# Projection slots in three of four steps, split queries by parity, and idle matmuls in an attention and GRU kernel

## The edit

Shares go to the steps of a block whose number is not 3 modulo 4; y is transposed in steps 3, 7, 11 and 15 of a chunk. VectorE waits for a chunk's projected n behind the first transpositions of the step and not ahead of them. The split queries hi, mid and lo have two buffers, by the parity of the group, with semaphores by parity. `keep_busy(n)` issues n matmuls on a tile of zeros, whose sums nobody reads, at four places early in attention.

```diff
-Y_LAG = 4
+Y_AT = [KF * k + KF - 1 for k in range(KF)]
+SLOTS = [at for at in range(BLOCK) if at % KF != KF - 1]
-            FILL_AT[BLOCK * (n - 1) + KF * at + f] = (len(SHARES), f)
+            FILL_AT[BLOCK * (n - 1) + SLOTS[KF * at + f]] = (len(SHARES), f)
...
+        self.side, self.turn = n % 2, n // 2
...
-    q_hi = sb("q_hi", [P, T], BF16)
-    q_mid = sb("q_mid", [P, T], BF16)
-    q_lo = sb("q_lo", [P, T], BF16)
+    q_hi, q_mid, q_lo = ([sb(f"q_{part}_{i}", [P, T], BF16) for i in range(2)] for part in ("hi", "mid", "lo"))
...
-        wait(eng, stacked2, STACKED2 * G.n)
-        wait(eng, stacked1, STACKED1 * G.n)
-        eng.tensor_copy(q_hi[:, :], q_live[:, :]).then_inc(hi_made, 1)
+        hi, mid = q_hi[G.side], q_mid[G.side]
+        wait(eng, stacked2[G.side], STACKED2 * G.turn)
+        wait(eng, stacked1[G.side], STACKED1 * G.turn)
+        eng.tensor_copy(hi[:, :], q_live[:, :]).then_inc(hi_made, 1)
...
+                if projected.n > 1:
+                    pool.wait_ge(stacked1[side], STACKED1 * projected.turn)
+                    pool.wait_ge(stacked2[side], STACKED2 * projected.turn)
+                pool.tensor_tensor(q_lo[side][:, :], q_live[:, :], q_mid[side][:, :], ALU.subtract).then_inc(lo_made, 1)
...
+        def keep_busy(count):
+            for _ in range(count):
+                pe.matmul(final[:, :], idle[:, 0:P], idle[:, :], start=True, stop=True)
...
                 pe.matmul(bank[:, :], keys1[G.third][:, h, times(i)], qrys1[G.third][:, h, :],
                           start=True, stop=True).then_inc(peek_done, 1)
+                if G.n == 0:
+                    keep_busy(1)
...
             if i == 0 and h == 0:
+                if G.n == 0:
+                    keep_busy(12)
                 pe.wait_ge(max_in, PLACED * (G.n + 1))
-                pe.wait_ge(stacked2, STACKED2 * (G.n + 1))
+                pe.wait_ge(stacked2[G.side], STACKED2 * (G.turn + 1))
...
-        for _ in range(WARM_UP):
-            pe.matmul(final[:, :], idle[:, 0:P], idle[:, :], start=True, stop=True)
+        keep_busy(WARM_UP)
...
                     project(early)
+                    keep_busy(6)
                     if early.n == 0:
                         pe.wait_ge(const_in, 32)
                     turn_values(early)
+                keep_busy(14)
...
-            if t > CH and t % CH == Y_LAG + KF:
+            if t > CH and t % CH == Y_AT[-1] + 2:
                 copy_y(t // CH - 1)
...
-            if t % CH == 0 and t > 0:
-                dve.wait_ge(gi_made, shares_until("n", t // CH))
             dve.wait_ge(r_done, t + 1)
             turn_r(t, 0)
             turn_n_and_z(t, 0)
             if t == 0:
                 dve.wait_ge(gi_made, RZ_SHARES + PC)
+            elif t % CH == 0:
+                dve.wait_ge(gi_made, shares_until("n", t // CH))
...
-            if t > CH and Y_LAG <= t % CH < Y_LAG + KF:
-                turn_y(t // CH - 1, t % CH - Y_LAG)
+            if t > CH and t % CH in Y_AT:
+                turn_y(t // CH - 1, Y_AT.index(t % CH))
```

More of the change, by code:

```diff
@@ L181, in attention @@
     hi_made, rest_made, mid_made, lo_made = sem("hi_made"), sem("rest_made"), sem("mid_made"), sem("lo_made")
-    stacked1, stacked2 = sem("stacked1"), sem("stacked2")
+    stacked1, stacked2 = ([sem(f"stacked{n}_{i}") for i in range(2)] for n in (1, 2))
     v_turned, v_copied = sem("v_turned"), sem("v_copied")
@@ L210, in split @@
         eng.wait_ge(q_masked, G.n + 1)
-        wait(eng, stacked2, STACKED2 * G.n)
-        wait(eng, stacked1, STACKED1 * G.n)
-        eng.tensor_copy(q_hi[:, :], q_live[:, :]).then_inc(hi_made, 1)
+        hi, mid = q_hi[G.side], q_mid[G.side]
+        wait(eng, stacked2[G.side], STACKED2 * G.turn)
+        wait(eng, stacked1[G.side], STACKED1 * G.turn)
+        eng.tensor_copy(hi[:, :], q_live[:, :]).then_inc(hi_made, 1)
         eng.wait_ge(hi_made, G.n + 1)
-        eng.tensor_tensor(q_live[:, :], q_live[:, :], q_hi[:, :], ALU.subtract).then_inc(rest_made, 1)
+        eng.tensor_tensor(q_live[:, :], q_live[:, :], hi[:, :], ALU.subtract).then_inc(rest_made, 1)
         eng.wait_ge(rest_made, G.n + 1)
-        eng.tensor_copy(q_mid[:, :], q_live[:, :]).then_inc(mid_made, 1)
+        eng.tensor_copy(mid[:, :], q_live[:, :]).then_inc(mid_made, 1)
     @block.sync
@@ L234, in stack @@
             for buffers, quarter in places:
-                sp.dma_start(buffers[G.third][DK * quarter:DK * quarter + DK, :, :], part[:, :]).then_inc(done, 16)
+                sp.dma_start(buffers[G.third][DK * quarter:DK * quarter + DK, :, :],
+                             part[G.side][:, :]).then_inc(done[G.side], 16)
         def stack_first(G):
@@ L256, in stack_second @@
                              row[G.batch:G.batch + 1, :].rearrange("o (h t) -> o h t", h=1)
-                             .to_broadcast([1, HG, T])).then_inc(stacked2, 16)
+                             .to_broadcast([1, HG, T])).then_inc(stacked2[G.side], 16)
         def place_max(G):
@@ L309, in _ @@
                 pool.wait_ge(mid_made, projected.n + 1)
-                pool.tensor_tensor(q_lo[:, :], q_live[:, :], q_mid[:, :], ALU.subtract).then_inc(lo_made, 1)
+                side = projected.side
+                if projected.n > 1:
+                    pool.wait_ge(stacked1[side], STACKED1 * projected.turn)
+                    pool.wait_ge(stacked2[side], STACKED2 * projected.turn)
+                pool.tensor_tensor(q_lo[side][:, :], q_live[:, :], q_mid[side][:, :], ALU.subtract).then_inc(lo_made, 1)
             if G.exists:
@@ L466, in peeks @@
             if first == 0 and last > 0:
-                pe.wait_ge(stacked1, STACKED1 * (G.n + 1))
+                pe.wait_ge(stacked1[G.side], STACKED1 * (G.turn + 1))
             for s in range(first, last):
```

## The program it belongs to

```python
# L0: attention over 512 positions, 8 heads of 32; queries, keys and values are the same q
q = xt @ Wq.T
scores = scale * einsum('bhqd,bhkd->bhqk', qh, qh)
logits = (scores * cmask + (1 - cmask) * NEG) * rmask
out = (softmax(logits) @ qh) @ Wo.T
x = x + out.transpose(0, 2, 1)                # (16, 256, 512)
# L1: a GRU over 256 steps of 512 features, from h = cond
gi = x_t @ W_ih + b_ih
gh = h @ W_hh + b_hh
r, z = sigmoid(i_r + h_r), sigmoid(i_z + h_z)
n = tanh(i_n + r * h_n)
h = (1 - z) * n + z * h
x = x + all h
```

## The kernel as it stood

| | before |
|---|---|
| median of 3 runs (lowest to highest) | 920.15 us (915.87 to 920.22) |
| the profiled execution | 927.88 us |
| its span, slowest core (core 6) | 924.6 us |
| spans of the 8 cores | 911.4 to 924.6 us |
| mean granted TensorE clock, cores 0 to 3 / 4 to 7 (median) | 0.986 / 0.970 |
| PE busy | 878.8 us (95%) |
| DVE / ACT / POOL busy | 56% / 48% / 21% |
| chain that ended last | PE 74%, DVE 8%, ACT 3% |

### Its profile

One profiled execution on the slowest core, in us unless ns is written; L12 is line 12 of the kernel. 1 busy time (PEld: TensorE's weight loads), 2 busy tenths in 40 slices (PEclk: granted clock), 3 DMA queues, 4 the chain that ended last, 5 costly groups with the idle time before them and its releaser, 6 DMA issues.

```text
span 924.6 us, 59480 instructions; the slowest of 8 cores (911.4 to 924.6 us)
## 1 busy us (share of the span) xinstructions
PE 878.8 (95%) x26591; PEld 699.4 (76%) x26598; DVE 513.3 (56%) x2672; ACT 445.3 (48%) x2439; POOL 195.4 (21%) x612
## 2 busy tenths in 40 slices
PE   6698999999999999999999999999999999999997
PEld 2222378888888888888888888888888888788776
DVE  3658447555555555555555555555555555555554
ACT  1245545455454545455554454454454454444544
POOL 3477721111111121111111111111111211111111
PEclk8799999999999999999999999999998999999999
DMA  7785300000000000000000000000000000000000
GB/s 128 124 189 156 109 11 9 9 5 13 5 13 4 14 5 24 5 13 5 13 4 13 4 5 24 5 13 4 13 4 13 5 25 5 12 5 10 8 5 14
DMA packets 13922, 24.25 MB, mean 26 GB/s; under 512 B 1858, under 2 KB 10722, under 8 KB 13668
## 3 DMA queue, kind: packets, MB, share of 16 engines
q1 hardware_dynamic: 13668, 20.46, 9.8%
HBM read 9.91 MB, written 1.05 MB: 12 GB/s over the span
## 4 chain that ended last, share of the span: by engine, by line
PE 74%; DVE 8%; ACT 3%; issue 1%
PE zn_sums L963 40%; PE r_sums L963 29%; PE gi_sum L938 3%; DVE n_pairs L886 2%; DVE turned L881 2%; ACT z_triples L843 2%; DVE states L900 2%; PE gi_sum L944 1%; ACT h_triples L846 1%; DVE turned_z L888 1%; PE y_turned L956 0%; ACT L827 0%; ACT y_rows L820 0%; DVE y L722 0%; ACT r_sums L811 0%
## 5 line engine op out<-in xcount | busy, mean ns | idle before, releaser
L963 PE MATMUL zn_sums<-whh,states 128*2 128x128 f32 x16384 | 561.8, 277 | 1.0 <-issue 0.3
L963 PEld LDWEIGHTS zn_sums<-whh,states 128*2 128x2 f32 x16384 | 420.8, 86 | 45.2 <-DVE states L900 3.9
L963 PE MATMUL r_sums<-whh,states 128*2 128x128 f32 x8192 | 326.4, 276 | 17.8 <-DVE states L900 15.6
L963 PEld LDWEIGHTS r_sums<-whh,states 128*2 128x2 f32 x8192 | 197.2, 86 | 82.4 <-DVE states L900 70.1
L769 POOL COPY h_triples<-states 128x4 f32<-128x4 f32 x512 | 96.8, 189 | 670.6 <-DVE states L900 670.6
L881 DVE STREAM_TRANSPOSE turned<-r_sums 128x64 f32<-128x64 f32 x256 | 67.9, 265 | 256.3 <-PE r_sums L963 256.3
L838 ACT ACTIVATE turned<-turned 128x4 f32<-128x4 f32 x256 | 40.4, 158 | 283.6 <-DVE turned L881 283.6
L843 ACT ACTIVATE z_triples<-turned_z 128x4 f32<-128x4 f32 x512 | 106.4, 208 | 111.7 <-DVE turned_z L888 111.4
L886 DVE STREAM_TRANSPOSE n_pairs<-zn_sums 128x64 f32<-128x64 f32 x512 | 155.0, 303 | 7.1 <-PE zn_sums L963 3.5
L900 DVE TENSOR_TENSOR_SCAN states<-z_triples,h_triples 128x12 f32<-128x12 f32 x512 | 93.4, 182 | 88.9 <-ACT h_triples L846 62.6
L888 DVE STREAM_TRANSPOSE turned_z<-zn_sums 128x64 f32<-128x64 f32 x512 | 106.1, 207 | 0.0
(11 more groups left out here) (91 smaller groups left out, 420.7 us busy)
## 6 DMA issues: line engine op xcount, KB each, us to landing
wih<-in_wih SPq DMA_DIRECT2D x4, 768.0 KB, 7.2
whh<-in_whh SPq DMA_DIRECT2D x4, 768.0 KB, 8.0
keys<-q_hi SPq DMA_DIRECT2D x12, 128.0 KB, 3.5
qrys<-q_hi SPq DMA_DIRECT2D x12, 128.0 KB, 3.6
even_seeds<-seed_rows SPq DMA_DIRECT2D x16, 96.0 KB
odd_seeds<-seed_rows SPq DMA_DIRECT2D x16, 96.0 KB
x_proj<-in_x SPq DMA_DIRECT2D x4, 256.0 KB, 3.4
keys<-q_mid SPq DMA_DIRECT2D x8, 128.0 KB, 4.3
```

The source lines that it names most:

```text
L963: mm = pe.matmul(bank[DK * j:DK * j + B, 0:PAIR], states[:, t, k // PC, :, k % PC, 2], whh[:, k, j, at:at + PAIR], start=False, stop=(k == ...
```

## Expected

In the recurrence TensorE and the chain of one step were taken as almost even, at 3.00 us a step. Gains of 2.5 (y) + 2 + 1 (clock) = 5.5 us turn 920.15 into 914.6 us, range 908 to 919.

## Measured

Run time went down by 0.8%.

The changed kernel takes 911.81 us in the median, against 919.15 us for the kernel before in the same comparison: a ratio of 0.992, with a 95% interval of 0.9896 to 0.9944, so 7.3 us or 0.8% faster. Executions in which the cores of one die ran at a lower clock than the others are left out of every ratio, and of one experiment (the double buffers alone) too few were left to give one.

The account below looks back on a forecast made before the run.

Parts of the forecast that it names:

- The transposition of y: Recurrence: twelve steps with y behind a share take 3.21 us; in free steps y costs close to nothing, gaining 2.5 us.
- The spread of the shares: Recurrence: a share fits TensorE's 0.19 us wait, so moving shares to three of every four steps is worth nothing by itself.
- The double buffers: Start: group 1's split queries no longer wait for group 0's stacking; neither 19.32 nor 33.33 us is behind that wait.
- The idle matmuls: Start: they raise TensorE's clock from 0.50 in 34 to 38 us; 2 us there, 1 us more for following stretches.
- The way to the other side: Start: some 42 low-clock idle matmuls push TensorE past 19.32 us, adding 10 us, about 925 us; chance of slower 0.07.

## Afterwards

### Why the prediction was right or wrong

The time was forecast at 914.6 us, in 908 to 919, and is 911.8 us; the direction and the range hold, but one of the steps was wrong and the size of another, and that the sum came near is in part luck.

**Main cause.** The change gains at two places. The recurrence begins 3.35 us earlier (124.06 against 127.41 us, the mean over the cores of two profiled executions; 2.5 to 2.8 us against two other executions with the start of before). The main part of that is that VectorE's split of the q of group 2, the third of attention's four groups, into its three bf16 parts no longer waits for the DMAs that stack the parts of group 1: with the double buffers alone the recurrence began 2.0 to 2.8 us earlier, and with idle matmuls on top of them 0.2 to 0.9 us earlier still. And the twelve steps in which y is transposed behind a share of the input projection no longer stretch, which is 3.04 us by the steps of the trace before; by time, y moved alone gave 1.3 us, with an interval from 0 to 2.5. By the traces the two together are 6.4 us in the mean of the cores, and the slowest core's time fell by 7.3 us.

**The transposition of y: right.** The prediction said that a step with y behind a share takes 3.21 us and one without 3.00 us, so that twelve of them moved into free steps give 2.5 us. The step is 3.00 us long after, on the core and in the chunk looked at. With only y moved the ratio was 0.9986 (0.9973 to 1.0), 1.3 us, which agrees with 2.5 us only at the edge of its interval; with shares and y moved it was 0.9979 (0.996 to 0.9997), 1.9 us.

**The spread of the shares: not contradicted.** The prediction gave it nothing, since a share fits into the 0.19 us for which TensorE waits in a free step. The changed kernel with its shares put back in a row took 0.9942 of the time of the kernel before (0.9923 to 0.9961), the changed kernel itself 0.992 (0.9896 to 0.9944): 2 us less, but the intervals overlap.

**The double buffers: wrong, and this is the step that failed.** The prediction looked at the first peek (19.32 us) and the first score (33.33 us), found neither behind the wait that goes, and gave the double buffers nothing. That reading of the two places was right: with the double buffers alone they start at 19.69 and 33.13 us in the mean over the cores, against 19.50 and 33.52 before. But the wait that counted was a later instance of the same wait, one group further on. The split of group 2, on VectorE, stands in the middle of its reductions for group 1; it waited 0.67 us in the mean (up to 1.5 us) for the DMA that stacked group 1 last, and everything behind it waited too. With the double buffers alone that wait is 0.04 us, the maxima of group 1 are turned 2.2 us earlier, and the recurrence begins 2.0 to 2.8 us earlier, depending on which of three executions with the old start it is compared with. The gain is larger than the wait because the clock fell behind it: TensorE stood for 1.30 to 2.73 us at that place before, and 1.29 to 1.33 us with double buffers, and in 46 to 50 us it was granted 0.60 to 0.77 on four of the eight cores before and 1.00 on all with double buffers. The cores of three executions without double buffers and without idle matmuls bear that out: the ten whose split waited for less than 0.1 us began the recurrence at 125.5 us in the mean, the seven whose split waited for more than 0.9 us at 128.4 us. By time the double buffers alone are not told from nothing (917.45 and 923.07 us in the two executions that can be compared, against 920.09); added to the moved shares and y they took the ratio from 0.9979 to 0.9954, which is 2.3 us, with intervals that overlap.

**The idle matmuls: the clock rose as forecast, but the term of 3 us was too large.** The prediction counted 2 us for the first scores at the full clock and 1 us for what follows. With the idle matmuls alone the clock did rise from 0.50 to 1.00 in 34 to 38 us, and VectorE had its masked q 2.0 us earlier (39.39 against 41.43). But the wait of the split grew from 0.67 to 1.41 us, TensorE stood for 1.7 to 4.0 us behind it, the clock in 42 to 46 us fell under 1.00 on seven of the eight cores, and the kernel took 919.67 us against 920.09: nothing. What was won ahead of the wait went into a longer wait and into the clock behind it. With the wait gone the idle matmuls bring the recurrence forward by 0.2 to 0.9 us; the changed kernel still loses the clock in 42 to 46 us on three of its eight cores (0.57, 0.58 and 0.73). So the 3 us that were put down to the clock are about the size of the gain at the start, but idle matmuls are less than 1 us of it, and only behind the double buffers. That this term, too large, and the nothing for the double buffers, too small, nearly made up for each other is the luck in the sum.

The Trainium skill, "TensorE: Matmul & The Clock Gate", in its section on HAM oscillation, describes this second cost: a wait for a DMA between groups of matmuls can throttle the array again, so that the next group starts cold. The trace agrees, with VectorE's reductions as what TensorE waited for: with the idle matmuls alone, behind a wait of 2.53 us, matmuls that had started 0.22 us apart started 0.43 us apart.

**The way to the other side: didn't come about.** The prediction's way to a slower kernel had the idle matmuls run at the low clock and push the first peek past 19.32 us. The first peek starts at 19.70 us in the mean over the cores, against 19.50 before; idle matmuls beside the peeks start 0.22 us apart, at the full level, and VectorE's reductions, not TensorE, set the pace there (busy for 6.00 of the 6.00 us from 24 to 30 us on core 0).

**What stays open.** The parts made alone don't add up: the moved shares and y gave 1.9 us, idle matmuls nothing, and the double buffers 2.0 to 2.8 us at the start, against 7.3 us for all. Up to 0.9 us of the difference is explained, the gain of the idle matmuls that needs the double buffers. The steps that are longer than 3.00 us and have nothing to do with y cost 8.45 us in the profiled execution of before and 4.50 us after. Part of that is the lower clock of cores 4 to 7 in that execution of before, and most of what varies on the other cores goes with the waits told of in the last section; no run here ties either to a part of the change.

### What to carry to other kernels

When a buffer is doubled, look at every later use of the wait that goes, not only at the first: an in-order engine that waits in the middle of another group's work passes its wait on to all of it. Work that is made faster ahead of a wait for a DMA can gain nothing until that wait is gone, as the idle matmuls alone did here (919.67 us against 920.09), so the two changes are judged together or in the order of the chain. And where a step is exactly as long as its engine's work, the place for extra work is the steps that have a little idle time, however few they are.

### What the runs showed of the hardware that was not expected

At a granted clock of 1.00 TensorE's weight loads can still stand without anything in the profile that they wait for. The waits of the weight loads in the recurrence, 130 to 900 us, for core 6 of the kernel with double buffers alone (engine, line, waited for: us in total, times, longest):

```profile
PEld zn_sums L971 <- issue: 10.8, 29, 0.7
...
PEld r_sums L971 <- issue: 3.2, 9, 1.2
```

And for core 3 of the changed kernel:

```profile
PEld r_sums L978 <- issue: 0.5, 2, 0.3
PEld zn_sums L978 <- issue: 0.5, 2, 0.2
```

"issue" means that nothing the profile shows was waited for. These are 14.0 us in 38 waits against 1.0 us in 4, and the two cores' recurrences are 792.2 and 773.8 us long. Over the 60 cores of all eight traces whose clock in the recurrence was 1.00, the sum of these waits and what the steps take beyond 3.00 us go together with a correlation of 0.92.

The traces say where these waits stand. Counted through the instructions of TensorE, all 824 of them (eight traces, eight cores each, 140 to 900 us) come, core by core, at one place in every 256 instructions, to within one. And each ends 1.2 to 1.6 us after a packet of the instruction queue has landed, while the places without a wait are passed up to 3.3 us after a landing. So the waits are tied to blocks of instructions that land late. Why a block is late on one core and not on another, no run here shows.

The Trainium skill, "Runtime: NRT & Kernel Launch", in its section on instruction fetch mechanics, says that an engine's sequencer fetches its instructions in blocks of 16 KiB by a DMA queue of its own, and that the cost is mostly hidden. The page of the profile shows blocks of that size (208 packets with 3.41 MB before, 16.4 KB each), and the traces agree that most are hidden: of some 12,800 such places, 824 have a wait. On the core with the most waits they still add up to 12.8 us.
